# Projections in row halves, exponentials over two banks, and twelve more score pairs in the expert stage of a transformer layer

### What does this kernel compute?

```python
xn = layernorm(x)
q, k, v = ((xn @ W.T + b) for W, b in ((Wq, bq), (Wk, bk), (Wv, bv)))   # 16 heads of 16
probs = softmax((q * 0.25) @ k.T)
attn = (probs @ v) @ Wo.T + bo
h = silu(xn @ Wg[e]) * (xn @ Wu[e])                  # for each expert e, 256 wide
ffn = sum over e of weights(xn @ Wr)[e] * (h @ Wd[e])
out = x + attn + ffn
```

### Which lines change?

It has four parts. (1) 140 pairs of score banks, where 128 were, are placed in the expert stage; the 26 first attention rounds then hold six maxima and the rest seven, and none is left after 110 rounds as before. (2) From round 110 on, scores go to three slots of two banks, and one exponential covers two banks. (3) From the first unit of Wq on, projections and transpositions are issued as halves of 64 rows, the lower half of one unit between the upper halves of the unit before. (4) At the start TensorE runs three matmuls on a tile of ones, and ScalarE normalises the first group's lower tiles before the first high parts of a weight.

```diff
+MORE_PAIRS = 12
+FIRST_SPLIT = AT["w", 2, 0]
...
-            n, total, pairs = (step - FIRST_STEP) * 2 * PLACES + place, (STEPS - FIRST_STEP) * 2 * PLACES, EARLY_SUPERS * PAIRS
+            n, total, pairs = (step - FIRST_STEP) * 2 * PLACES + place, (STEPS - FIRST_STEP) * 2 * PLACES, EARLY_SUPERS * PAIRS + MORE_PAIRS
...
+            pe.wait_ge(c.v_ones, 2)
+            for n in range(3):
+                nc.tensor.matmul(bank(UBANKS - 1), c.v[:, n * P:(n + 1) * P], c.v[:, 0:GT], start=True, stop=True)
...
+            def half_of(unit, out, h, slot):
+
+                kind, g, i = unit
+                rows, last = slice(h * GROUP, (h + 1) * GROUP), h == 1 and slot == slots(unit) - 1
+                if kind == "w":
+                    for o in range(KC):
+                        ins = nc.tensor.transpose(out[:, o * P + h * GROUP:o * P + (h + 1) * GROUP], wnat[g][rows, o, i * P:(i + 1) * P], ident[rows, rows])
...
+                else:
+                    k, (hw, hx) = slot // 3, ((0, 0), (0, 1), (1, 0))[slot % 3]
+                    ins = nc.tensor.matmul(out, wT[1 if kind == "k" else 2][hw][rows, k, i * P:(i + 1) * P], xT[g % 2][hx][rows, k, :],
+                                           start=(h == 0 and slot == 0), stop=last, skip_group_check=True)
+                return ins
...
+                count = slots(unit)
+                trailing = slots(UNITS[n - 1]) - 1 if n > FIRST_SPLIT else 0
+                emitted = 0
+                for slot in range(count):
+                    ins = half_of(unit, bank(n % UBANKS), 0, slot)
+                    if slot == count - 1:
+                        ins.then_inc(lower_done, 1)
+                    if slot == 0:
+                        if n >= FIRST_SPLIT + 2:
+                            upper_half(n - 2, slots(UNITS[n - 2]) - 1)
+                        if n > FIRST_SPLIT:
+                            pe.wait_ge(lower_done, n - FIRST_SPLIT)
+                    while emitted < (slot + 1) * trailing // count:
+                        upper_half(n - 1, emitted)
+                        emitted += 1
...
                 if unit == ("w", 0, 0):
                     root(0)
-                if unit == ("x", 0, 0):
                     norm(0)
...
+            nc.gpsimd.memset(c.v[:, 0:2 * GT], 1.0).then_inc(ones_first, 1)
+            pool.wait_ge(ones_first, 1)
...
-LATER_BANKS = (SUPERS - EARLY_SUPERS) * SUPER_BANKS
-ROUND = "smmssmsvsmmssmvms"
+MORE_BANKS = 2 * MORE_PAIRS
+LATER_BANKS = (SUPERS - EARLY_SUPERS) * SUPER_BANKS - MORE_BANKS
+SIX, SEVEN, SLOW_ROUNDS = "svsmmssmsvsmmssm", "smmssmsvsmmssmvms", 26
...
+WIDE = "ssssvssssv"
+WIDE_FROM = next(r for r in range(SUPERS * ROUNDS) if maxima_before(r) == LATER_BANKS)
+WIDE_SLOTS = 3
...
+                if s * ROUNDS + r < WIDE_FROM:
+                    wait_bank("s", x)
+                elif x < WIDE_FROM * SPR + 2 * WIDE_SLOTS:
+
+                    pe.wait_ge(st_read, WIDE_FROM * SPR)
+                    pe.wait_ge(sc_read, LATER_BANKS)
+                elif i % 2 == 0:
+                    pe.wait_ge(st_read, x - 2 * WIDE_SLOTS + 2)
...
+                            nc.scalar.activation(pr[:, x % PROBS:x % PROBS + 2, :], wide_banks(x).rearrange("p (n q) -> p n q", n=2), ACT.Exp
+                                                 ).then_inc(st_read, 2)
```

More of the change, by code:

```diff
@@ L299, in token_phase @@
         xn_upper = sem("xn_upper_tiles_done")
+        ones_first, lower_done = sem("first_values_set"), sem("lower_halves_of_units_done")
         unit_full, unit_high = sem("unit_full"), sem("unit_high_ready")
@@ L438, in values, with whole @@
                 return last
+            pe.wait_ge(c.v_ones, 2)
+            for n in range(3):
+                nc.tensor.matmul(bank(UBANKS - 1), c.v[:, n * P:(n + 1) * P], c.v[:, 0:GT], start=True, stop=True)
+            def whole(unit, out):
+                kind, g, i = unit
+                if kind == "w":
+                    return turn_weight(out, g, i)
+                if kind == "x":
+                    return turn_tokens(out, g, i)
+                if kind == "v":
+                    return values(out, g, i)
+                w = 1 if kind == "k" else 2
+                return product(nc, out, pieces(wT[w], i * P, P), pieces(xT[g % 2]))
@@ new lines, in slots @@
+            def slots(unit):
+                kind, g, i = unit
+                return 1 if kind in "wx" else 4 if kind == "v" and is_own(g) else 6
+            def half_of(unit, out, h, slot):
+                kind, g, i = unit
+                rows, last = slice(h * GROUP, (h + 1) * GROUP), h == 1 and slot == slots(unit) - 1
+                if kind == "w":
+                    for o in range(KC):
+                        ins = nc.tensor.transpose(out[:, o * P + h * GROUP:o * P + (h + 1) * GROUP], wnat[g][rows, o, i * P:(i + 1) * P], ident[rows, rows])
+                elif kind == "x":
+                    for t in range(TPG):
+                        ins = nc.tensor.transpose(out[:, t * P + h * GROUP:t * P + (h + 1) * GROUP], x_in[g % XRING][rows, t, i * P:(i + 1) * P],
+                                                  ident[rows, rows])
+                elif kind == "v" and is_own(g):
+                    for n in (2 * slot, 2 * slot + 1):
+                        k, (hx, hw) = n // 4, ((0, 0), (0, 1), (1, 0), (1, 1))[n % 4]
+                        ins = nc.tensor.matmul(out[:, 0:VR], xT[g % 2][hx][rows, k, i * P:(i + 1) * P], wT[0][hw][rows, k, :],
+                                               start=(h == 0 and n == 0), stop=(last and n == 7), skip_group_check=True)
+                elif kind == "v":
+                    k, (hx, hw) = slot // 3, ((0, 0), (0, 1), (1, 0))[slot % 3]
+                    for j in range(2):
+                        t = 2 * i + j
+                        ins = nc.tensor.matmul(out[:, j * D:(j + 1) * D], xT[g % 2][hx][rows, k, t * P:(t + 1) * P], wT[0][hw][rows, k, 0:D],
+                                               start=(h == 0 and slot == 0 and j == 0), stop=last, skip_group_check=True)
+                else:
[3 more added lines that the diff above has]
+                return ins
@@ new lines, in wait_operands @@
+            def wait_operands(unit):
+                kind, g, i = unit
+                if kind == "w":
+                    pe.wait_ge(w_loaded[g], DMA)
+                elif kind == "x":
+                    if g >= 2:
+                        pe.wait_ge(xn_done, g + 1)
+                else:
+                    wait_free(pe, ("x", g, KC - 1))
+                    if kind == "v" and is_own(g):
+                        pe.wait_ge(consts, 3)
+                    if kind in "kq":
+                        wait_free(pe, ("w", 1 if kind == "k" else 2, KC - 1))
@@ L440, in _, with upper_half @@
+            def upper_half(n, slot):
+                ins = half_of(UNITS[n], bank(n % UBANKS), 1, slot)
+                if slot == slots(UNITS[n]) - 1:
+                    ins.then_inc(unit_full, 1)
             pe.wait_ge(ident_ready, 1)
-            for n, (kind, g, i) in enumerate(UNITS):
-                out = bank(n % UBANKS)
+            for n, unit in enumerate(UNITS):
                 if n >= UBANKS:
                     wait_free(pe, UNITS[n - UBANKS])
[L446 to L461, removed]
+                wait_operands(unit)
+                if n < FIRST_SPLIT:
+                    whole(unit, bank(n % UBANKS)).then_inc(unit_full, 1)
+                    continue
+                count = slots(unit)
[13 more added lines that the diff above has]
+                        emitted += 1
@@ L463, in _ @@
+            total = len(UNITS)
+            upper_half(total - 2, slots(UNITS[total - 2]) - 1)
+            pe.wait_ge(lower_done, total - FIRST_SPLIT)
+            for slot in range(slots(UNITS[total - 1])):
+                upper_half(total - 1, slot)
             terms = [(k, a, b) for k in range(KC) for a, b in ((0, 0), (0, 1), (1, 0))]
@@ L495, in score_pair @@
                     wait_first_rows(pe, c, s)
+                    if s == SLOTS - 1:
+                        pe.wait_ge(c.ones_in, CONSTANT_ROWS * DMA)
                 if idx == BANKS // 2:
@@ L968, in pair_maxima @@
                     dve.wait_ge(pair_full, n + 1)
-                    nc.vector.tensor_reduce(c.mx[s][:, :, t, b], pair_banks(n).rearrange("p (g k) -> p g k", g=2), AX.X,
+                    nc.vector.tensor_reduce(c.mx[s % 2][:, :, t, b], pair_banks(n).rearrange("p (g k) -> p g k", g=2), AX.X,
                                             ALU.max).then_inc(pair_read, 1)
@@ L999, with pattern, maxima_before @@
 SUPER_BANKS = 2 * OT * BANKS
-LATER_BANKS = (SUPERS - EARLY_SUPERS) * SUPER_BANKS
-ROUND = "smmssmsvsmmssmvms"
+MORE_BANKS = 2 * MORE_PAIRS
+LATER_BANKS = (SUPERS - EARLY_SUPERS) * SUPER_BANKS - MORE_BANKS
+SIX, SEVEN, SLOW_ROUNDS = "svsmmssmsvsmmssm", "smmssmsvsmmssmvms", 26
+def pattern(r):
+    return SIX if r < SLOW_ROUNDS else SEVEN if r < WIDE_FROM else WIDE
+def maxima_before(r):
```

(63 more changed lines are left out.)

### Where does the old version spend its time?

The page is one execution under the profiler, slowest core; times in us unless marked ns, Lnnn a source line. Parts: engine busy times, 40 slices in busy tenths (PEclk is TensorE's granted clock), DMA queues, the critical chain, the costliest instruction groups (busy, mean ns, idle before and its releaser), DMA issues.

```text
span 857.1 us, 15727 instructions; the slowest of 8 cores (847.1 to 857.1 us)
## 1 busy us (share of the span) xinstructions
PE 821.5 (96%) x6100; PEld 439.2 (51%) x6100; DVE 724.2 (84%) x1152; ACT 670.7 (78%) x1311; POOL 175.1 (20%) x146
## 2 busy tenths in 40 slices
PE   4899999999989999999999999999999999999998
PEld 3798999979984333333333333333333333332334
DVE  3866899999976999999999999999999999990902
ACT  3874545555536889989989898898899889889995
POOL 2841678888861000000000000000000000000000
PEclk9999999999997999999999999999999999999999
DMA  7586993110000020320402122040231001001001
GB/s 227 160 232 236 160 186 81 37 39 2 1 2 2 1 38 26 44 38 2 68 2 38 40 29 38 2 69 1 38 56 14 1 2 14 1 1 14 1 1 50
DMA packets 27650, 42.73 MB, mean 50 GB/s; under 512 B 6772, under 2 KB 19188, under 8 KB 26000
## 3 DMA queue, kind: packets, MB, share of 16 engines
q1 hardware_dynamic: 26200, 41.58, 22.7%
q10 hardware_dynamic: 1376, 0.14, 0.1%
HBM read 27.54 MB, written 11.57 MB: 46 GB/s over the span
## 4 chain that ended last, share of the span: by engine, by line
PE 35%; DVE 33%; issue 1%; ACT 0%; DVEq 0%
DVE mx L1265 32%; PE banks L1171 18%; PE banks L1154 10%; PE banks L1146 7%; PE banks L1197 1%; ACT pr L1253 0%; DVE aT L1320 0%; DVE nm L130 0%; DVE base L1324 0%; ACT aT L1258 0%; PE banks L1221 0%; DVE quotient L1313 0%; DVE turned L146 0%; ACT oT L1240 0%; PE banks L1215 0%
## 5 line engine op out<-in xcount | busy, mean ns | idle before, releaser
L1253 ACT ACTIVATE pr<-banks 128x512 f32<-128x512 f32 x1024 | 525.7, 691 | 57.0 <-PE banks L1154 56.3
L1265 DVE TENSOR_REDUCE mx<-banks 128x1 f32<-128x512 f32 x768 | 478.4, 683 | 30.4 <-PE banks L1146 29.9
L1154 PE MATMUL banks<-qr,kr 64*128 64x512 f32 x1024 | 330.5, 438 | 0.5 <-PEq L242 0.5
L1146 PE MATMUL banks<-kr,qr 62*128 62x512 f32 x768 | 268.2, 440 | 9.3 <-DVE mx L1265 1.4
L1171 PE MATMUL banks<-pr,v 128*32 128x512 f32 x2048 | 274.6, 608 | 1.5 <-ACT oT L1240 1.5
L1154 PEld LDWEIGHTS banks<-qr,kr 64*128 64x128 f32 x1024 | 162.5, 185 | 148.2 <-ACT pr L1253 125.5
L1146 PEld LDWEIGHTS banks<-kr,qr 62*128 62x128 f32 x768 | 124.9, 185 | 147.2 <-ACT pr L1253 88.9
L969 DVE TENSOR_REDUCE mx<-banks 128x2 f32<-128x1024 f32 x128 | 148.4, 1219 | 4.2 <-PE banks L503 2.7
L473 PE MATMUL banks<-xT,experts 64*128 64x512 f32 x768 | 138.6, 393 | 0.7 <-issue 0.7
L473 PEld LDWEIGHTS banks<-xT,experts 64*128 64x128 f32 x768 | 101.6, 186 | 5.8 <-issue 0.9
L485 PE MATMUL banks<-experts,part 64*128 64x256 f32 x768 | 87.2, 287 | 2.8 <-issue 2.8
(11 more groups left out here) (116 smaller groups left out, 380.1 us busy)
## 6 DMA issues: line engine op xcount, KB each, us to landing
kr<-k_parts_d SPq DMA_DIRECT2D x96, 128.0 KB, 5.2
k_parts_d<-part SPq DMA_DIRECT2D x16, 512.0 KB, 4.8
x_place<-in_x SPq DMA_DIRECT2D x8, 512.0 KB, 7.4
qr<-q_parts_d SPq DMA_DIRECT2D x48, 64.0 KB, 2.3
raw<-in_L_ffn_Wg SPq DMA_DIRECT2D x8, 256.0 KB, 6.4
raw<-in_L_ffn_Wu SPq DMA_DIRECT2D x8, 256.0 KB, 6.4
raw<-in_L_ffn_Wd SPq DMA_DIRECT2D x8, 256.0 KB, 6.5
q_parts_d<-part SPq DMA_DIRECT2D x4, 512.0 KB, 4.2
```

The lines of the kernel that those rows point to most:

```text
L1146: nc.tensor.matmul(bank_of("m", n), c.qr[to % SLOTS][r0:r0 + TOP, t * P:(t + 1) * P], c.kr[to % SLOTS][r0:r0 + TOP, b * GT:(b + 1) * GT], ...
L1154: nc.tensor.matmul(bank_of("s", x), c.kr[s % SLOTS][r0:r0 + GROUP, k0:k0 + P], c.qr[s % SLOTS][r0:r0 + GROUP, j * GT:(j + 1) * GT], start= ...
L1253: nc.scalar.activation(pr[:, x % PROBS, :], bank_of("s", x), ACT.Exp).then_inc(st_read, 1)
L1265: nc.vector.reduce_max(c.mx[to % 2][:, grp, t, b:b + 1], bank_of("m", n), AX.X).then_inc(sc_read, 1)
```

### What were the times without the change?

| | |
|---|---|
| time, median of 3 runs | 858.22 us (855.82 to 907.17) |
| profiled execution | 859.04 us, span 857.1 us |
| TensorE matmul busy | 821.5 us (96%) |
| VectorE busy | 724.2 us (84%) |
| ScalarE busy | 670.7 us (78%) |
| GpSimd busy | 175.1 us (20%) |
| chain that ended last | TensorE 35%, VectorE 33% of the span |

### What did the forecast say?

Bounds: TensorE in projections, VectorE in the expert stage, VectorE, ScalarE and the ring in attention, ScalarE in the last rounds. 858 + 12.5 - 16 - 5.5 - 3 - 1.5 = 844.5 us; 845 expected, 836 to 856 in 8 of 10 cases.

### Faster or slower?

Slower: a run takes 0.53% more time than it did.

The changed kernel takes 862.1 us in the median (860.36 to 938.93, 6 runs), the one before 858.34 us beside it. The ratio is 1.0053, 95% interval 1.0038 to 1.0069: slower by about 4.5 us, and outside the predicted 836 to 856 us. The highest times of several kernels here (907, 939 us) are disturbed executions that the ratios leave out.

What follows compares the result with a forecast made beforehand.

Steps and rivals of the forecast that it cites:

- a gain of 3 us: Projections and transpositions: two halves side by side cost nearly one full matmul, so issuing halves saves only about 3 us.
- VectorE bounds the expert stage: Expert stage, 100 to 253 us: VectorE's two-bank maxima run back to back, so added pairs meet an engine without slack.
- Twelve more pairs add 12.5 us: Expert stage: twelve more reductions at 1.18 us each add about 14 us, perhaps 12; the sum uses 12.5.
- Six maxima a round bring the round to 4.0 us, which takes 16 us off: First 26 attention rounds: six maxima instead of seven shorten a round from 4.6 to about 4.0 us, saving about 16 us.
- a floor of ScalarE of 8 x 0.46 = 3.7 us: Attention rounds: eight exponentials at 0.46 us each set ScalarE's minimum of 3.7 us a round.
- the prediction's own rival, the ring: Attention: the ring keeps six-maxima rounds at 4.5 us, the added 12 to 14 us stay, 863 us; no separate chance given.
- The net of the moved pairs, 2 to 4 us: Expert and attention stages together: moving maxima gains only 2 to 4 us; a two-bank reduction costs 1219 ns, two single 2 x 683.
- The wide rounds, 5.5 us net: Last 18 attention rounds: one exponential over two banks saves 7 us, less 1.5 us for draining the ring.
- the 0.1 us borrowed from VectorE's fixed part: Wide rounds: saving a pair of exponentials if ScalarE's fixed part is a share like VectorE's 147 ns.
- the 1.5 us for the drain at the switch: Switch to the wide rounds: draining the ring of banks costs 1.5 us.
- The start, 1.5 us: Kernel start: early matmuls and earlier normalisation may return 1 to 2 us; the sum uses 1.5.

### Why was the prediction wrong?

**The main cause: the half-height projections cost about 10 us, where a gain of 3 us was forecast.** The changed kernel with only the projections and transpositions put back to full height took 0.9928 times the kernel before, instead of 1.0053: 10.7 us. The kernel before with only the halves added took 1.0114 times itself, 9.8 us more. The step that failed was "two halves side by side cost nearly what one full costs, so the gain is small, about 3 us". Its first part held: in the trace after, 22 alternating halves of 256 columns go by at 0.066 us each, 0.13 us a pair with a wait in it, against 0.12 us for a whole one, and a slot of 512 columns takes 0.23 us either way. But from "nearly the same" no gain follows: the two rows that the prediction compared give 2 x 1.56 = 3.12 us for twelve pairs of halves against 2.96 us for twelve whole ones. And it never asked whether every half has a partner. The Trainium skill, "TensorE: Matmul & The Clock Gate", section "Why this matters for your kernels", says that a matmul over 32 rows takes the time of one over 128 and that the gain lies in running tiles concurrently; the trace agrees for 64 rows: a half with no partner took 0.119 us, as much as a whole one.

On the slowest cores the experts start 8.0 us later (91.1 against 83.1 us). The transpositions of the third group of tokens, from which on the halves run without a pause, start 0.8 us earlier; the stretch to the next group takes 1.2 us more, the four groups behind it 4 x 1.04 = 4.2 us more, and the last stretch, with the queries, 3.4 us more. The parts of the loss:

- Lone halves. Units are interleaved with the unit before them, but a transposition unit has one slot and a product unit six. Around each group's transpositions five upper halves and six lower slots find no partner but short transpositions. With the transpositions whole, a group took 7.14 us with every half paired and 8.86 us with those halves alone: 1.7 us for the pairing by itself. The change, which runs its transpositions beside the lone halves, is at 7.55 us, and the whole units at 6.51 us. That is 1.04 us for each of the groups that hold only keys and values.
- The wait for the lower halves. Even with every half paired, one slot in each unit takes 0.33 us instead of 0.23 us, at the place where TensorE waits until the unit's lower halves are complete. That is 0.4 us a group. From the last transpositions (66.96 us) to the experts (91.07 us) the changed kernel takes 24.1 us, the one before 20.7 us (62.40 to 83.11). An estimate from the 0.1 us: the sixteen product units of that stretch make 1.6 of these 3.4 us; the rest is left to the lone halves around the last transpositions and to the upper halves of the very last unit, which have no partner either.
- The clock. From 24 to 38 us the granted clock is 0.82 in the mean of the cores with the halves and 0.96 without; at the lower of its levels, 1.2 GHz, a slot of the projections takes 0.43 us instead of 0.23 us. The stretch from the third group's transpositions to the fourth's shows the price: on cores whose clock was 1.00 it took 6.49 us in the kernel with only the halves and 6.53 to 6.56 us in the one before, so that halves cost nothing more in it; in the mean of the cores it took 8.66 us in the changed kernel and 7.05 us in the one before. So the lower clock costs about 1.6 us more than before. From 82 to 105 us it is 0.93 on seven of eight cores after, and these take 18.9 to 19.0 us from the first expert matmul to the first pair; the eighth, at 1.00, takes 17.4 us, as every core before does. That is 1.5 us. What lowered the clock was not isolated: in the kernel with only the halves it fell too, without any early matmul. In the kernel with every half paired it was 0.63 on the slowest core, where the same stretch took 11.35 us (9.18 us on the changed kernel's slowest core); so its experts start at 91.1 us there, no earlier, though 1.7 us earlier in the mean of the cores.

Nothing of this is absorbed later. The prediction said that VectorE bounds the expert stage, and it does, but its work there cannot begin until the projections are done, so that a late start moves everything behind it.

**"Twelve more pairs add 12.5 us": 9.9 us.** VectorE takes 161.1 / 139 = 1.16 us a pair when it never idles; before, it took 151.2 / 127 = 1.19 us, with small gaps that closed. The mechanism was right and the size a little too large.

**"Six maxima a round bring the round to 4.0 us, which takes 16 us off": 9.6 us on the slowest core, 6.9 us at equal clock.** The step that failed is that VectorE alone, above a floor of ScalarE of 8 x 0.46 = 3.7 us, sets such a round. The floor itself was only a little low: behind the last maximum the kernel before starts 144 exponentials from 773.07 to 843.0 us, 0.485 us each (the 0.46 came from dividing a window by its record count, 30 / 65).

```profile
773.07 12.36 ACT L1253 ACTIVATE pr<-banks 128x512 f32<-128x512 f32 x25 [0.25 <-PE banks L1154]
```

In the rounds with six maxima the timeline joins the exponentials into one row too, in the kernel after:

```profile
284.54 15.56 ACT L1366 ACTIVATE pr<-banks 128x512 f32<-128x512 f32 x29
```

But that row covers short waits. Views of shorter stretches of it show single exponentials beside TensorE's products with the values (L1282) and the next score (L1265), and the last line is the chain of work from 300 to 340 us:

```profile
300.75 1.07 PE L1282 MATMUL banks<-pr,v 128*32 128x512 f32 x8
301.13 0.60 ACT L1366 ACTIVATE pr<-banks 128x512 f32<-128x512 f32 x1
301.61 0.62 ACT L1366 ACTIVATE pr<-banks 128x512 f32<-128x512 f32 x1
301.75 0.49 PE L1265 MATMUL banks<-qr,kr 64*128 64x512 f32 x1
302.28 0.60 ACT L1366 ACTIVATE pr<-banks 128x512 f32<-128x512 f32 x1
...
by line: PE banks L1282 47.3%; PE banks L1265 38.3%; PE banks L1250 15.3%
```

Three exponentials of four start 0.48 to 0.49 us behind the one before, as in the first two of these rows. Every fourth, as the last of them, starts 0.67 us behind it, 0.04 us after the score that it reads has ended (301.75 + 0.49). The chain lies on TensorE alone: half a round takes 1.00 us from the products with the values to the next score and 1.12 us for seven banks of scores and maxima, together 2.12 us, so 4.25 us a round. By this chain TensorE's order of work sets the round, a term that the prediction did not have. Whether TensorE's own work or a bank of the ring that it waits for makes these 2.12 us was not tried, so that the prediction's own rival, the ring, stays open. VectorE, no longer the bound, idles: 88.18 us busy from 300 to 400 us in the kernel after, 94.36 us from 400 to 500 us in the one before.

With the change from one pair of heads to the next in it, the 26 rounds take 111.7 us (4.30 each). In the kernel before the first 26 take 120.2 us (4.62 each) on the three cores whose clock was 1.00 from the first round on: 8.5 us, of which the rounds with seven maxima behind them take 1.4 us back (389.6 against 388.2 us). The rest of the 9.6 us is not the change's: the slowest core of the kernel before ran its first rounds at the lower clock (0.50 from 268 to 272 us, 21.5 us for the first four rounds instead of 18.6 us).

**The net of the moved pairs, 2 to 4 us: in the range by luck.** With the pairs put back the kernel took 1.0086 instead of 1.0053 times the kernel before, 2.8 us; the cores' traces give 0.9 us in the mean from the first pair to the first wide exponential. But on the two cores of that run whose clock stayed at 1.00 this stretch is 1.4 to 1.8 us shorter than in the changed kernel: at equal clock moving the pairs costs a little, since 9.9 us are added and about 8 us come off up to the first wide exponential. The other six ran their first attention rounds at the lower clock, which no core of the changed kernel did; the prediction had no such term.

**The wide rounds, 5.5 us net: 3.7 us.** The mechanism held. An exponential over two banks starts every (847.0 - 782.0) / 71 = 0.92 us, two single ones take 2 x 0.485 = 0.97 us, so about 0.05 us is saved a pair, 4 us over 72 pairs, and not the 0.1 us borrowed from VectorE's fixed part; of the 1.5 us for the drain at the switch little is left to see. Without the wide rounds the stretch from the last maximum to the last exponential is 70.3 to 70.4 us on the cores, with them 66.6 to 66.7 us. The device times alone would not show it: 1.0070 against 1.0053 times the kernel before, 1.5 us, with intervals that overlap.

**The start, 1.5 us: about right.** With whole units and the early matmuls and normalisation kept, the first expert matmul starts at 79.1 us in the mean of the cores against 80.8 us before: 1.7 us, from one execution of each in which the cores lie 5 to 7 us apart, and 0.9 us between the slowest cores (82.2 and 83.1 us).

The forecast of the other side (863 us by rounds that stay at 4.5 us) came near the measured time but not by its cause: the rounds did shorten, to 4.25 us, and the loss arose in the projections. These stood in the sum with minus 3 us and were not thought of as a way to lose.

### What carries over to other kernels?

Splitting a full-height matmul into two halves of 64 rows can gain nothing by itself: the pair costs what the whole did, so count before the change how many halves will stand without a partner of equal length, and what every wait between the halves costs; uneven units, such as a short transposition between two long products, are where partners are missing. Price an instruction from an unbroken run of it, first start to last start; a count in a window came out too low (0.46 against 0.485 us). Before a stage is priced by its busiest engines, add up the order of work of the engine that feeds them: here TensorE's 4.25 us a round stood above both VectorE's share and ScalarE's floor. Compare stages only between cores that ran at the same clock; 2.7 of 9.6 us here were the clock's. And when a stage is cheap to delay because another engine bounds the next one, check whether that engine's work can start any earlier: here it could not, and 8 us went straight to the end.

### What did the runs show of the hardware that was not expected?

- A row of the timeline that joins many instructions is no proof of an unbroken run: 29 exponentials in 15.56 us, one row, start 0.48 to 0.49 us apart save every fourth, which starts 0.67 us after the one before.
- The slowest core of the kernel before entered the attention stage at the lower clock (0.50 from 268 to 272 us), and four more of its cores took 20.4 us or more for the first four rounds instead of 18.6 us; in the changed kernel none did (16.7 us for four rounds of six maxima). What makes the difference was not tried.
- At the place where TensorE waits on a semaphore of its own halves, a slot takes 0.33 us in a stream of slots of 0.23 us.
- The granted clock early in the kernel differs from core to core in one execution: from 24 to 38 us between 0.70 and 0.89 in the changed kernel, between 0.63 and 1.00 in the one with every half paired (the changed kernel's first expert matmul starts between 84.0 and 91.1 us, core by core). In the kernel before, the records of core 6 give 1.00 from 9 to 24 us, and yet twelve products of 256 columns take 2.93 us there, at 15.33 us; with whole units and the early matmuls one core did the same twelve in 1.68 us:

```profile
11.87 1.68 PE L439 MATMUL banks<-wv,xT 128*128 128x256 f32 x12 [1.62 <-DVE xT L934]
```

The record of the clock is thus no proof of full speed in the first 24 us; the pace of the matmuls is.
